# Two instead of three weight buffers, three instead of four slabs, wider LayerNorm tiles and an expanded mask row in an eight-core three-sublayer kernel

## The chip, the cores and the metric

The kernel runs on 8 cores of one Trainium2 chip. Every core works on its own 1,024 of the 8,192 tokens and reads all weights itself; the cores exchange nothing. The metric is the device time in microseconds of the slowest core.

## What is computed

Three sublayers with residuals, each behind a LayerNorm: a feed-forward with grouped 4-bit weights, a projection whose weight is masked in 32x32 blocks, and the feed-forward again (with the same weights).

```python
x = x + 0.5 * ffn(layernorm(x))     # w = qweight * scales + scaled_zeros, one scale per 128 inputs
x = x + attn(layernorm(x))          # w = weight, a 32x32 block is zero where its mask is all zero
x = x + 0.5 * ffn(layernorm(x))
# x: (4, 2048, 4096) f32; all weights 4096 x 4096; ffn(h) = h @ w.T + bias, attn likewise
```

## The kernel before

Each core keeps its 1,024 x 4,096 residual `R` in SBUF in f32 (8 token tiles of 128). The work is six passes, called (sublayer, half): (0,0), (0,1), (1,0), (1,1), (2,0), (2,1). A half is four token tiles, 512 tokens.

**A pass** begins with `emit_apply_transpose`. For each of its four token tiles ScalarE writes the normalised tile in bf16 in four pieces of 1,024 columns into the two buffers `xnb0`, `xnb1` in turn (L265). TensorE transposes each piece in two groups of four matmuls into one of three PSUM banks (L281), and VectorE copies each group into `xnT` (L294). `xnb_guard` makes ScalarE wait until the transposes of the piece that last used the same buffer are done.

**The matmul rounds.** Then come 16 rounds (`emit_mm_round`, index `og`), each for 256 output columns: four quarters of 32 matmuls (L624), each quarter reading one weight slab of 128 x 2,048 bf16 (512 KB) and all of `xnT`'s part, four bias matmuls (L633), and two additions into `R` on VectorE (L665). The slabs are four buffers used in turn (`slots`, L572). `load_q` (L596) brings a quarter's slab from DRAM; quarters 0 and 2 are issued on SP's queue, 1 and 3 on ScalarE's. Each load waits for the matmuls that last read its buffer (`slab_guard`).

**Where weights come from.** In pass (0,0) no slab is loaded: `emit_dq_quarter` makes the feed-forward weights on the chip (TensorE with a diagonal of the scales, ScalarE eviction into a slab, L385), three quarters ahead of their use, and SP writes each slab to the DRAM scratch `scr_f` for the later passes. The same pass reduces the mask to one value per block. During pass (0,1) `emit_attn_q` makes the masked projection weights. There are 128 chunks of 128 x 1,024, nine of them emitted after each round's matmuls. A chunk goes through these steps:

```python
W(g, "g", sWr_a[wslot], wr_a_guard[wslot])   # POOL: the buffer's last write to DRAM has landed
g.dma_start(out=wtb[wslot][:], in_=...)      # L526, f32 in DRAM to bf16 in SBUF
W(v, "v", sWtb[wslot], wtb_load[ch])         # VectorE: the load has landed
ins = v.tensor_tensor(dv, dv, sel, ALU.mult) # L543, four times, 256 columns each
W(s, "s", eV, mult_done[ch])                 # SP
s.dma_start(out=..., in_=wtb[wslot][:])      # L549, to the scratch scr_a
```

The chunk buffers `wtb` are three, used in turn (`wslot = ch % 3`, L520). `sel` reads each value of `bmsel_sb` 32 times in a row.

**What sets the order.** Every engine and queue works through its own list in the order in which the code emits it; semaphores alone link them. VectorE's list in pass (0,1) has, per round: the two additions into `R` (they wait for the round's last matmul), then nine chunks' multiplications, in some rounds LayerNorm statistics (L216). SP's list has the slab loads of quarters 0 and 2 of a round, then the nine chunk writes emitted after that round, then the next round's two slab loads. In pass (2,1) SP also writes a finished token tile of 2 MB to `y` after each of the rounds 8 to 11 is emitted (L780), and four more at the end (L788).

Of the kernel before, what the change touches and what calls it, by code (L numbers as in the profile page):

```python
# [38 lines left out]
def build_nc():  # L39
    nc = bass.Bass("TRN2", target_bir_lowering=False)  # L40
# [214 lines left out]
    def emit_apply_transpose(tiles, mm_guard):  # L255
        blk = BLK()
        for i, t in enumerate(tiles):
            for iq in range(4):
                xb = xnb[iq % 2]

                def f_ap(s, t=t, xb=xb, iq=iq):
# [2 lines left out]
                    W(s, "a", eT, xnb_guard[iq % 2])
                    apply_done[t] = eA.inc(s.activation(  # L265
                        xb[:], bass.AP(R, t * D + 1024 * iq, [[8 * D, 128], [1, 1024]]),
                        AF.Identity, scale=istd[:, t:t + 1], bias=nmi[:, t:t + 1]))
# [2 lines left out]
                for kqh in range(2):  # L270
                    kq = 2 * iq + kqh
# [3 lines left out]
                    def f_tr(t_, t=t, xb=xb, kqh=kqh, kq=kq, b=b):  # L275
# [568 lines left out]
```

How the kernel before makes its waits and increments, by code:

```python
    def dma(self, instr):  # L28
        instr.then_inc(self.h, 16)
        self.n += 16
        return self.n
# [1 line left out]
    def inc(self, instr):  # L33
        instr.then_inc(self.h, 1)
        self.n += 1
        return self.n
# [66 lines left out]
    def W(eng, key, sem, val):  # L103
        if val is None or val <= 0:
            return
        k = (key, id(sem))
        if val > hwm.get(k, 0):
            eng.wait_ge(sem.h, val)
            hwm[k] = val
```

## Time and profile before

| what | us |
|---|---|
| median of 2 runs | 3108.36 (3103.21 to 3113.51) |
| the profiled execution | 3113.38 |
| its span, slowest core (core 3) | 3111.8 |
| spans of the eight cores | 3074.8 to 3111.8 |
| TensorE busy with matmuls (sum) | 1802.4 |
| VectorE, ScalarE, POOL busy | 891.6, 759.7, 204.3 |

The profile is of one execution, on its slowest core; times of instructions are from the span's start. A busy time is a sum over instructions, and a wait is idle time of an engine before an instruction, put down to what released it. Differences are best formed against the profiled execution's own 3113.38 us, and then moved to the median.

### The profile page before, as it was taken

The numbers are of one execution on the slowest core, as the hardware profiler recorded it, in microseconds if no ns is written. First come the engines' busy times: TensorE is split into PE (matmuls) and PEld (weight loads), VectorE is DVE, ScalarE is ACT, GpSimd is POOL, SyncE is SP. The second block draws the span as 40 slices with busy tenths as digits, with TensorE's granted clock in tenths as the row PEclk, the third lists the DMA queues.
The fourth block names the chain that finished last, engine by engine and source line by source line (L and its number), as shares of the span: only waits on it lengthen the run. The fifth ranks groups of instructions, "written<-read, shape, count | busy, mean of one in ns | idle before, by whom it ended". The sixth has DMA issues, their size and how long they took to land.

```text
span 3111.8 us, 37023 instructions; the slowest of 8 cores (3074.8 to 3111.8 us)
## 1 busy us (share of the span) xinstructions
PE 1802.4 (58%) x14785; PEld 1434.6 (46%) x14785; DVE 891.6 (29%) x1604; ACT 759.7 (24%) x752; POOL 204.3 (7%) x392
## 2 busy tenths in 40 slices
PE   0155536546465432324242424899677959996996
PEld 0133324334243322313131324788566848885885
DVE  1633343333433422343333232100223131002000
ACT  0574545546556500000000003200500050004000
POOL 0011111111111001010101000000000000000000
PEclk9997767768777666757666766899798969997998
DMA  7043443433333226465656561455233514552585
GB/s 231 2 99 82 102 95 83 97 93 100 100 89 108 53 61 138 111 139 129 133 127 149 123 143 48 109 143 147 71 101 110 144 46 134 145 144 69 145 248 189
DMA packets 140871, 356.48 MB, mean 115 GB/s; under 512 B 23664, under 2 KB 40224, under 8 KB 138656
## 3 DMA queue, kind: packets, MB, share of 16 engines
q1 hardware_dynamic: 71280, 193.10, 19.7%
q0 software_dynamic: 41200, 67.68, 13.4%
q10 hardware_dynamic: 28224, 93.34, 11.0%
q8 instruction: 121, 1.98, 0.3%
q14 instruction: 46, 0.38, 0.1%
HBM read 304.27 MB, written 83.89 MB: 125 GB/s over the span
## 4 chain that ended last, share of the span: by engine, by line
PE 48%; DMA 20%; ACT 14%; DVE 9%; issue 5%; another core or an unknown queue 2%; SPq 0%; ACTq 0%; DVEq 0%; POOL 0%; POOLq 0%
PE psMM L624 44%; DMA wtb<-wt_t 5%; DMA mb<-mask 5%; ACT L385 4%; DMA slab<-scr_f 4%; ACT L265 4%; ACT xnb L265 3%; DMA scr_a<-wtb 3%; DVE wtb L543 3%; DVE S L434 2%; ACT slab L385 2%; DVE stats L216 2%; PE psMM L633 2%; DMA qbf<-qw 1%
## 5 line engine op out<-in xcount | busy, mean ns | idle before, releaser
L624 PE MATMUL psMM<-slab,xnT 128*128 128x256 bf16 x12288 | 1474.6, 285 | 542.6 <-DMA slab<-scr_f 505.0
L624 PEld LDWEIGHTS psMM<-slab,xnT 128*128 128x128 bf16 x12288 | 1246.6, 102 | 752.3 <-issue 561.4
L665 DVE TENSOR_TENSOR R<-R,psMM 128x512 f32<-128x512 f32 x192 | 123.3, 684 | 1197.7 <-PE psMM L633 1197.7
L385 ACT ACT_TABLE_LOAD x256 | 328.4, 1283 | 388.7 <-PE psDQ L363 384.8
L245 ACT ACT_TABLE_LOAD x24 | 30.8, 1283 | 1206.1 <-DVE mv L238 1206.1
L342 DVE TENSOR_TENSOR diag<-idnh_sb,scl_sb 128x512 bf16<-128x512 bf16 x256 | 172.9, 691 | 357.0 <-PE psDQ L363 356.6
L281 PE MATMUL psDQ<-idn_sb,xnb 128*128 128x128 bf16 x768 | 95.1, 301 | 297.8 <-ACT xnb L265 293.2
L265 ACT ACT_TABLE_LOAD x96 | 123.2, 1283 | 487.6 <-PE psMM L633 448.4
L543 DVE TENSOR_TENSOR wtb<-wtb,bmsel 128x256 bf16<-128x256 bf16 x512 | 178.7, 420 | 202.2 <-DMA wtb<-wt_t 201.8
L281 PEld LDWEIGHTS psDQ<-idn_sb,xnb 128*128 128x128 bf16 x768 | 72.7, 135 | 319.7 <-issue 319.7
L434 DVE TENSOR_REDUCE S<-mb 128x32 bf16<-128x1024 int8 x128 | 153.1, 1216 | 183.1 <-DMA mb<-mask 182.4
L447 PE MATMUL psBM<-S,nbsel_sb 128*128 128x128 bf16 x32 | 8.5, 264 | 326.6 <-DVE S L434 326.6
L294 DVE CAST xnT<-psDQ 128x512 bf16<-128x512 f32 x192 | 123.5, 686 | 116.7 <-PE psDQ L281 116.5
L447 PEld LDWEIGHTS psBM<-S,nbsel_sb 128*128 128x128 bf16 x32 | 3.3, 104 | 331.6 <-issue 331.6
L385 ACT ACTIVATE slab<-psDQ 128x512 bf16<-128x512 f32 x256 | 153.1, 598 | 2.9
L358 PE MATMUL psDQ<-zrow,halfc 1*128 1x512 bf16 x256 | 100.5, 393 | 86.6 <-ACT slab L385 32.1
L216 DVE BATCH_NORM_STATS2 stats<-R 128x6 f32<-128x512 f32 x192 | 116.3, 679 | 61.6 <-DMA R<-x_in 61.1
L313 POOL DMA_DIRECT2D zrow<-zr x128 | 63.5, 496 | 868.5 <-PE psDQ L363 827.7
L265 ACT ACTIVATE xnb<-R,nmi,istd 128x1024 bf16<-128x1024 f32 x96 | 119.3, 1243 | 1.2
L526 POOL DMA_DIRECT2D wtb<-wt_t x128 | 67.6, 528 | 786.5 <-DMA scr_a<-wtb 726.9
L363 PE MATMUL psDQ<-diag,qbf 128*128 128x128 bf16 x1024 | 105.7, 228 | 0.0
L363 PEld LDWEIGHTS psDQ<-diag,qbf 128*128 128x128 bf16 x1024 | 60.0, 100 | 65.0 <-issue 65.0
(28 smaller groups left out, 232.3 us busy)
## 6 DMA issues: line engine op xcount, KB each, us to landing
slab<-scr_f SPq DMA_DIRECT2D x96, 512.0 KB, 4.2
slab<-scr_f ACTq DMA_DIRECT2D x96, 512.0 KB, 4.2
qbf<-qw POOLq DMA_DIRECT2D x128, 256.0 KB, 4.0
scr_f<-slab SPq DMA_DIRECT2D x64, 512.0 KB, 3.4
wtb<-wt_t POOLq DMA_DIRECT2D x128, 256.0 KB, 5.4
scr_a<-wtb SPq DMA_DIRECT2D x128, 256.0 KB, 2.6
slab<-scr_a SPq DMA_DIRECT2D x64, 512.0 KB, 4.2
slab<-scr_a ACTq DMA_DIRECT2D x64, 512.0 KB, 4.5
```

The source lines that it names most:

```text
L216: eV.inc(v.bn_stats(stats6[:, lane + 6 * c: lane + 6 * c + 6], bass.AP(R, t * D + 512 * c, [[8 * D, 128], [1, 512]])))
L265: apply_done[t] = eA.inc(s.activation(xb[:], bass.AP(R, t * D + 1024 * iq, [[8 * D, 128], [1, 1024]]), AF.Identity, scale=istd[:, t:t + 1] ...
L281: ins = t_.matmul(psDQ[:, 512 * b + 128 * j:512 * b + 128 * (j + 1)], xb[:, 128 * (4 * kqh + j):128 * (4 * kqh + j + 1)], idn_sb[:], start ...
L294: dq_free[b] = (eV, eV.inc(v.tensor_copy(dst, src)))
L342: diag_ready[dslot] = (eV, eV.inc(v.tensor_tensor(dst, in0, in1, ALU.mult)))
L358: t_.matmul(psDQ[:, 512 * b:512 * (b + 1)], halfc[:], zrow[zslot][0:1, 512 * h:512 * (h + 1)], start=True, stop=False)
L363: ins = t_.matmul(psDQ[:, 512 * b + 128 * j:512 * b + 128 * (j + 1)], qbf[qslot][:, 512 * h + 128 * j:512 * h + 128 * (j + 1)], diag4[dslo ...
L385: dq_free[b] = (eA, eA.inc(s.activation(dst, srcp, AF.Identity)))
L434: ins = v.tensor_reduce(S1[nt % 2][:, 32 * c:32 * (c + 1)], mbuf[slot].rearrange("p (a b) -> p a b", b=32), axis=AX.X, op=ALU.add)
L543: ins = v.tensor_tensor(dv, dv, sel, ALU.mult)
L624: ins = t_.matmul(psMM[:, 1024 * pg + 256 * tb:1024 * pg + 256 * (tb + 1)], xnT[:, 512 * kt + 128 * tb:512 * kt + 128 * (tb + 1)], arena[s ...
L665: eV.inc(v.tensor_tensor(dst, dst, src, ALU.add))
```

## The change

Four edits, all paid for within the same SBUF.

1. The slab buffers fall from four to three (`arena`, `% 3` in `slots` and in the slot of a dequantised quarter, and the semaphores and guards that belong to them).
2. The chunk buffers `wtb` fall from three to two; the space becomes `bexp0`, 128 x 1,024.
3. A chunk's four multiplications of 256 columns become one copy of 1,024 columns that spreads `bmsel_sb` into `bexp0`, and one multiplication of 1,024 columns with it. The copy stands ahead of the wait for the chunk's load; it waits for the multiplication of the chunk before.
4. `xnb` tiles double to 2,048 columns: two pieces per token tile in place of four, and the buffer alternates with the token tile (`xnb[i % 2]`), so both pieces of a tile use one buffer.

```diff
-    arena = [E(nc.sbuf_tensor(f"slab{i}", [128, 2048], BF16)) for i in range(4)]
-    xnb = [E(nc.sbuf_tensor(f"xnb{i}", [128, 1024], BF16)) for i in range(2)]
+    arena = [E(nc.sbuf_tensor(f"slab{i}", [128, 2048], BF16)) for i in range(3)]
+    xnb = [E(nc.sbuf_tensor(f"xnb{i}", [128, 2048], BF16)) for i in range(2)]
...
-            for iq in range(4):
-                xb = xnb[iq % 2]
+            xb = xnb[i % 2]
+            for kh in range(2):
...
-                    W(s, "a", eT, xnb_guard[iq % 2])
+                    W(s, "a", eT, xnb_guard[i % 2])
                     apply_done[t] = eA.inc(s.activation(
-                        xb[:], bass.AP(R, t * D + 1024 * iq, [[8 * D, 128], [1, 1024]]),
+                        xb[:], bass.AP(R, t * D + 2048 * kh, [[8 * D, 128], [1, 2048]]),
                         AF.Identity, scale=istd[:, t:t + 1], bias=nmi[:, t:t + 1]))
...
-                for kqh in range(2):
-                    kq = 2 * iq + kqh
+                for kq in range(4):
...
-                xnb_guard[iq % 2] = eT.n
+                xnb_guard[i % 2] = eT.n
...
-                    slot = (4 * og + ihq) % 4
+                    slot = (4 * og + ihq) % 3
...
-            wslot = ch % 3
+            wslot = ch % 2
...
             def f_v(v, ch=ch, og=og, hh=hh, wslot=wslot):
+                W(v, "v", eV, bm_final[0])
+                if ch >= 1:
+                    W(v, "v", eV, mult_done[ch - 1])
+                sel = bass.AP(bmsel_sb, 128 * 4 * hh + 8 * og,
+                              [[4096, 128], [128, 4], [1, 8], [0, 32]])
+                c = eV.inc(v.tensor_copy(
+                    bexp[0].rearrange("p (a b c) -> p a b c", b=8, c=32), sel))
+                W(v, "v", eV, c)
                 W(v, "v", sWtb[wslot], wtb_load[ch])
-                W(v, "v", eV, bm_final[0])
-                ins = None
-                for kj in range(4):
-                    kt = 4 * hh + kj
-                    sel = bass.AP(bmsel_sb, 128 * kt + 8 * og,
-                                  [[4096, 128], [1, 8], [0, 32]])
-                    dv = wtb[wslot][:, 256 * kj:256 * (kj + 1)].rearrange(
-                        "p (a b) -> p a b", b=32)
-                    ins = v.tensor_tensor(dv, dv, sel, ALU.mult)
-                mult_done[ch] = eV.inc(ins)
+                mult_done[ch] = eV.inc(v.tensor_tensor(
+                    wtb[wslot][:], wtb[wslot][:], bexp[0][:], ALU.mult))
...
-        slots = [(slab_rr[0] + q) % 4 for q in range(4)]
+        slots = [(slab_rr[0] + q) % 3 for q in range(4)]
...
-               for i in range(3)]
+               for i in range(2)]
+        bexp = [stA.enter_context(nc.sbuf_tensor("bexp0", [128, 1024], BF16))]
```

VectorE at the first chunks of pass (0,1), before. `sWtb0` to `sWtb2` count the landed loads of the three chunk buffers, `eV` is VectorE's own counter:

```order
L665 TENSOR_TENSOR R<-R,psMM 128x2x256
L545 UNCONDITIONAL_BRANCH
L543 TENSOR_TENSOR wtb<-wtb,bmsel 128x256 [waits sWtb0,eV]
L543 TENSOR_TENSOR wtb<-wtb,bmsel 128x256 x3
L545 UNCONDITIONAL_BRANCH
L543 TENSOR_TENSOR wtb<-wtb,bmsel 128x256 [waits sWtb1]
L543 TENSOR_TENSOR wtb<-wtb,bmsel 128x256 x3
L545 UNCONDITIONAL_BRANCH
L543 TENSOR_TENSOR wtb<-wtb,bmsel 128x256 [waits sWtb2]
```

The same place in the changed kernel:

```order
L663 TENSOR_TENSOR R<-R,psMM 128x2x256
L543 UNCONDITIONAL_BRANCH
L537 COPY bexp<-bmsel 128x1024 [waits eV]
L541 TENSOR_TENSOR wtb<-wtb,bexp 128x1024 [waits eV,sWtb0]
L543 UNCONDITIONAL_BRANCH
L537 COPY bexp<-bmsel 128x1024 [waits eV]
L541 TENSOR_TENSOR wtb<-wtb,bexp 128x1024 [waits eV,sWtb1]
L543 UNCONDITIONAL_BRANCH
L537 COPY bexp<-bmsel 128x1024 [waits eV]
L541 TENSOR_TENSOR wtb<-wtb,bexp 128x1024 [waits eV,sWtb0]
```

A chunk's four multiplications (two rows) become a copy and one multiplication; the copy waits for VectorE's own last multiplication, not for the load, and the third chunk already comes back to buffer 0.

POOL at the first chunk loads, before. `sWa0` to `sWa2` count the landed writes of the chunk buffers, `eT` is TensorE's counter:

```order
L526 DMA wtb<-wt_t 128x1024 [waits eT,eV]
L531 UNCONDITIONAL_BRANCH
L526 DMA wtb<-wt_t 128x1024
L531 UNCONDITIONAL_BRANCH
L526 DMA wtb<-wt_t 128x1024
L531 UNCONDITIONAL_BRANCH
L526 DMA wtb<-wt_t 128x1024 [waits sWa0]
```

And in the changed kernel:

```order
L524 DMA wtb<-wt_t 128x1024 [waits eT,eV]
L529 UNCONDITIONAL_BRANCH
L524 DMA wtb<-wt_t 128x1024
L529 UNCONDITIONAL_BRANCH
L524 DMA wtb<-wt_t 128x1024 [waits sWa0]
L529 UNCONDITIONAL_BRANCH
L524 DMA wtb<-wt_t 128x1024 [waits sWa1]
```

The third load now waits for a write, where three went ahead freely before.

ScalarE at the end of the statistics and the first token tile of pass (0,0), in the changed kernel (`eA` is ScalarE's own counter):

```order
L267 UNCONDITIONAL_BRANCH
L264 ACTIVATE xnb<-R,nmi,istd 128x2048 [waits eA]
L267 UNCONDITIONAL_BRANCH
L264 ACTIVATE xnb<-R,nmi,istd 128x2048 [waits eT]
L267 UNCONDITIONAL_BRANCH
L264 ACTIVATE xnb<-R,nmi,istd 128x2048 [waits eA]
```

Before, the same tile had four rows of this kind; the first two waited for no transposes:

```order
L265 ACTIVATE xnb<-R,nmi,istd 128x1024 [waits eA]
L268 UNCONDITIONAL_BRANCH
L265 ACTIVATE xnb<-R,nmi,istd 128x1024
L268 UNCONDITIONAL_BRANCH
L265 ACTIVATE xnb<-R,nmi,istd 128x1024 [waits eT]
L268 UNCONDITIONAL_BRANCH
L265 ACTIVATE xnb<-R,nmi,istd 128x1024 [waits eT]
```

The second piece of every tile now waits for the transposes of the first piece of the same tile.

## Rows read from the trace of the kernel before

**Rows 1.** Windows: us, then busy us (count) per engine, TensorE clock, DMA share, GB/s.

```profile
165.00:1043.00 878.00, 480.56 (x3425) 317.14 (x3422) 330.76 (x406) 486.60 (x516) 132.31 (x252) 0.76 0.38 95
1138.00:1900.00 762.00, 258.76 (x2053) 213.25 (x2051) 236.30 (x619) 5.95 (x8) 65.97 (x125) 0.67 0.57 131
1965.00:2201.00 236.00, 236.00 (x2111) 204.83 (x2112) 19.29 (x30) 5.05 (x4) 0.00 (x0) 0.99 0.53 139
```

**Rows 2.** Waits in 1140 to 1900 us: total us, times, longest us.

```profile
PE psMM L624 <- DMA slab<-scr_f: 503.2, 15, 38.1
```

**Rows 3.** Chain that ended last: start us, us, what; round 0 and round 14.

```profile
1138.03 15.26 PE psMM L624 x128
...
1864.32 15.70 PE psMM L624 x128
```

**Rows 4.** Timeline of one round of pass (0,1): start us, us, engine, instruction [idle before].

```profile
1259.97 4.11 DVE L543 TENSOR_TENSOR wtb<-wtb,bmsel 128x256 bf16<-128x256 bf16 x12
1263.99 0.53 POOL L526 DMA_DIRECT2D wtb<-wt_t  x1 [24.89 <-DMA scr_a<-wtb]
1268.41 1.43 DVE L543 TENSOR_TENSOR wtb<-wtb,bmsel 128x256 bf16<-128x256 bf16 x4 [4.33 <-DMA wtb<-wt_t]
1270.68 2.77 DVE L543 TENSOR_TENSOR wtb<-wtb,bmsel 128x256 bf16<-128x256 bf16 x8 [0.84 <-DMA wtb<-wt_t]
1277.70 1.43 DVE L543 TENSOR_TENSOR wtb<-wtb,bmsel 128x256 bf16<-128x256 bf16 x4 [4.25 <-DMA wtb<-wt_t]
1279.97 1.43 DVE L543 TENSOR_TENSOR wtb<-wtb,bmsel 128x256 bf16<-128x256 bf16 x4 [0.84 <-DMA wtb<-wt_t]
1286.28 1.43 DVE L543 TENSOR_TENSOR wtb<-wtb,bmsel 128x256 bf16<-128x256 bf16 x4 [4.88 <-DMA wtb<-wt_t]
1293.91 15.89 PE L624 MATMUL psMM<-slab,xnT 128*128 128x256 bf16 x128 [35.24 <-DMA slab<-scr_f]
```

**Rows 5.** Landing times of chunk loads, then of chunk writes, all 128 each.

```profile
DMA to landing us min/median/max: 4.0/5.4/9.6
...
DMA to landing us min/median/max: 2.0/2.6/6.9
```

**Rows 6.** Groups by line and shape: busy us, mean ns | idle before.

```profile
L342 DVE TENSOR_TENSOR diag<-idnh_sb,scl_sb 128x512 bf16<-128x512 bf16 x256 | 172.9, 691 | 357.0 <-PE psDQ L363 356.6 <-issue 0.3
L434 DVE TENSOR_REDUCE S<-mb 128x32 bf16<-128x1024 int8 x128 | 153.1, 1216 | 183.1 <-DMA mb<-mask 182.4
L265 ACT ACT_TABLE_LOAD x96 | 123.2, 1283 | 487.6 <-PE psMM L633 448.4 <-PE psDQ L281 37.6
L265 ACT ACTIVATE xnb<-R,nmi,istd 128x1024 bf16<-128x1024 f32 x96 | 119.3, 1243 | 1.2
L245 ACT ACTIVATE istd<-mv 128x1 f32<-128x1 f32 x24 | 4.9, 204 | 0.3
```

**Rows 7.** Timeline, one LayerNorm piece of pass (0,0), and the start of the next.

```profile
127.35 1.24 ACT L265 ACTIVATE xnb<-R,nmi,istd 128x1024 bf16<-128x1024 f32 x1
...
128.73 1.01 PE L281 MATMUL psDQ<-idn_sb,xnb 128*128 128x128 bf16 x8 [1.54 <-ACT xnb L265]
129.43 1.29 DVE L294 CAST xnT<-psDQ 128x512 bf16<-128x512 f32 x2 [1.27 <-PE psDQ L281]
129.90 1.24 ACT L265 ACTIVATE xnb<-R,nmi,istd 128x1024 bf16<-128x1024 f32 x1
```

**Rows 8.** Landing times of slab loads in pass (1,0), then from 2960 to 3020 us.

```profile
DMA to landing us min/median/max: 3.8/4.5/5.2
...
DMA to landing us min/median/max: 5.7/7.9/11.3
```

**Rows 9.** Timeline of pass (2,1), round 8.

```profile
2964.85 0.38 SPq L780 DMA_DIRECT2D y<-R  x1
2968.33 10.65 PE L624 MATMUL psMM<-slab,xnT 128*128 128x256 bf16 x96
2979.92 3.65 PE L624 MATMUL psMM<-slab,xnT 128*128 128x256 bf16 x32 [0.94 <-DMA slab<-scr_f]
```

More of the change, by code:

```diff
@@ L85, in build_nc @@
     sGm = Sem(E(nc.semaphore("sGm")))
-    sArena = [Sem(E(nc.semaphore(f"sAr{i}"))) for i in range(4)]
-    sAr2 = [Sem(E(nc.semaphore(f"sAq{i}"))) for i in range(4)]
+    sArena = [Sem(E(nc.semaphore(f"sAr{i}"))) for i in range(3)]
+    sAr2 = [Sem(E(nc.semaphore(f"sAq{i}"))) for i in range(3)]
     sMb = [Sem(E(nc.semaphore(f"sMb{i}"))) for i in range(2)]
@@ L90, in build_nc @@
     sCst = Sem(E(nc.semaphore("sCst")))
-    sWr3 = [Sem(E(nc.semaphore(f"sWr{i}"))) for i in range(4)]
+    sWr3 = [Sem(E(nc.semaphore(f"sWr{i}"))) for i in range(3)]
     sWr_a = [Sem(E(nc.semaphore(f"sWa{i}"))) for i in range(3)]
@@ L129, in build_nc @@
     diag_guard = [0] * 2
-    wr3_guard = [0, 0, 0, 0]
+    wr3_guard = [0, 0, 0]
     arena_rdy = {}
@@ L146, in build_nc @@
     slab_load = {}
-    slab_guard = [0, 0, 0, 0]
+    slab_guard = [0, 0, 0]
     mm_done = {}
@@ L257, in emit_apply_transpose, with f_ap, f_tr @@
         for i, t in enumerate(tiles):
[L258 to L261 removed]
+            xb = xnb[i % 2]
+            for kh in range(2):
+                def f_ap(s, t=t, xb=xb, kh=kh, i=i):
                     W(s, "a", eV, nmi_done[t])
                     W(s, "a", eA, istd_done[t])
[L264 removed]
+                    W(s, "a", eT, xnb_guard[i % 2])
                     apply_done[t] = eA.inc(s.activation(
[L266 removed]
+                        xb[:], bass.AP(R, t * D + 2048 * kh, [[8 * D, 128], [1, 2048]]),
                         AF.Identity, scale=istd[:, t:t + 1], bias=nmi[:, t:t + 1]))
                 blk.scalar(f_ap)
[L270 to L271 removed]
+                for kq in range(4):
                     b = bank_seq[0] % 3
                     bank_seq[0] += 1
[L275 removed]
+                    def f_tr(t_, t=t, xb=xb, kh=kh, kq=kq, b=b):
                         W(t_, "t", sCst, idn_load[0])
@@ L281, in f_tr, with f_ev @@
                             ins = t_.matmul(psDQ[:, 512 * b + 128 * j:512 * b + 128 * (j + 1)],
-                                            xb[:, 128 * (4 * kqh + j):128 * (4 * kqh + j + 1)],
+                                            xb[:, 128 * (4 * kq + j):128 * (4 * kq + j + 1)],
                                             idn_sb[:], start=True, stop=True)
-                        tr_mm[(t, kq)] = eT.inc(ins)
+                        tr_mm[(t, kh, kq)] = eT.inc(ins)
                     blk.tensor(f_tr)
-                    def f_ev(v, t=t, kq=kq, b=b, i=i, mm_guard=mm_guard):
+                    def f_ev(v, t=t, kh=kh, kq=kq, b=b, i=i, mm_guard=mm_guard):
                         W(v, "v", eT, mm_guard)
-                        W(v, "v", eT, tr_mm[(t, kq)])
-                        dst = bass.AP(xnT, 512 * 4 * kq + 128 * i,
+                        W(v, "v", eT, tr_mm[(t, kh, kq)])
+                        dst = bass.AP(xnT, 512 * (16 * kh + 4 * kq) + 128 * i,
                                       [[32 * 512, 128], [512, 4], [1, 128]])
@@ L387, in emit_dq_quarter @@
             arena_rdy[(og, ihq)] = eA.n
-            slot = (4 * og + ihq) % 4
+            slot = (4 * og + ihq) % 3
             def f_wr(s, og=og, ihq=ihq, slot=slot):
```

## The prediction

> **What bounds the kernel now.** I read the windows first, one per pass. In pass (1,0) TensorE is busy 236.00 of 236.00 us: there the matmuls are the bound. In pass (0,1) it is busy 258.76 of 762 us [rows 1]. The waits of that pass name one line: the round's first matmul waits 15 times, 503.2 us in all, for a slab from DRAM [rows 2]. The landing of a slab takes about 6 us, so the slab is not slow but late. Why it is late stands in the order of SP's list: the slab load of quarter 0 is behind nine chunk writes, and these behind nine multiplications. The timeline of one round shows the whole loop [rows 4]: the additions into R end and the first multiplication starts near 1260.0, the ninth chunk's multiplication ends at 1286.28 + 1.43 = 1287.7, SP issues the chunk's write and behind it the slab load, and the matmuls start at 1293.91. Rounds 0 and 14 start at 1138.03 and 1864.32 [rows 3]: 726.3 us over 14 rounds, 51.9 us each, of which the chunk part is 27.7 us. So one number decides most of this change: how long nine chunks take.
>
> **The chunk ring, before.** The first three chunks lie in their buffers when the round ends: twelve multiplications in 4.11 us, 1.37 us a chunk [rows 4]. The other six must be fetched in the round. A buffer's turn is: multiplication ends, SP writes it, the write lands, POOL issues the load, it lands. I take the turns from the end of one multiplication to the start of the next one in the same buffer:
>
> - chunk 0 ends 1261.4 (1259.97 + 4.11/3), chunk 3 starts 1268.41: 7.0 us. POOL's issue at 1263.99 splits it: 2.6 us for the write with its hand-overs, 4.4 us for the load.
> - chunk 1 ends 1262.7, chunk 4 starts 1270.68: 8.0 us.
> - chunk 3 ends 1269.84, chunk 6 starts 1277.70: 7.9 us.
> - chunk 4 ends 1272.1, chunk 7 starts 1279.97: 7.9 us.
> - chunk 5 ends 1273.45, chunk 8 starts 1286.28: 12.8 us. It is the third transfer pair in flight, and the only bad one.
>
> The landing times say the same: loads 4.0 at the least and 5.4 in the median, writes 2.0 and 2.6 [rows 5].
>
> **The chunk ring, after.** With two buffers only two chunks lie ready and seven must be fetched; chunks 0, 2, 4, 6, 8 share a buffer, so the ninth chunk is four full turns behind the first instead of two behind the third. A turn without its multiplication I take as the mean of the four undisturbed ones, 7.7 us: with two buffers at most one other transfer is in flight beside it, as with those four. The bounds are 7.0 (the least seen) and (3 x 7.7 + 12.8) / 4 = 9.0 (every fourth turn as bad as the worst).
>
> The multiplication of 1,024 columns is not in the trace. Above, it is bounded by the 1,024-column reduction, 1216 ns, one column a step; below, by the nearest shorter one, 512 columns with a repeated operand, 691 ns [rows 6], if two columns go in a step. I take 0.7 us, since its operands are all two-byte and contiguous, which no instruction of this trace has; this is my choice, and the other end is a rival below. The Trainium skill (VectorE: DVE Perf Modes, "What auto-detection actually checks") has this rule: a two-source operation handles two 16-bit elements a cycle if every tensor steps by one, and a repeated element prevents it. The multiplications before repeat an element, so no row here shows the fast case.
>
> The copy into `bexp0` has the same bounds, 0.7 and 1.2 us. It stands ahead of the wait for the load, and VectorE sits idle 4.2 to 4.9 us before most late chunks [rows 4], so it costs nothing there. It is on the path only for the first chunk of a round, behind the additions into R. If that cover went (load already there), it would cost 0.7 us a turn.
>
> Nine chunks after: first copy 0.7, gap 0.1, multiplication 0.7, then four turns of 7.7 + 0.7 = 8.4: 1.5 + 33.6 = 35.1 us, against 27.7: +7.4 us a round. 14 rounds: +104 us. With 7.0: 1.5 + 30.8 = 32.3, +65 us. With 9.0: 1.5 + 38.8 = 40.3, +176 us. What follows in the round (slab load, cold matmuls of 15.9 us) stays; the longer idle time comes at a clock that is already at 0.67 over the pass [rows 1].
>
> **The slabs.** A load is issued when the buffer's last matmuls end. Four buffers leave three quarters of matmuls (3 x 3.65 = 10.95 us) until it is needed, three buffers leave two, 7.3 us. In pass (1,0) loads land in 3.8 to 5.2 us [rows 8]: still hidden, 0 us, and passes (1,1) and (2,0) are alike. Two microseconds of cover are left; a landing of 8 us would stop TensorE. In pass (0,1) SP's loads are late because of the chunks, not for want of a buffer; quarter 3's load, on ScalarE's list, now waits for quarter 0's matmuls, and still has two quarters. In pass (0,0) the eviction into a slab waits for the write of three quarters ago, which is far past: a round takes over 50 us there (878 us for 16 rounds [rows 1]).
>
> The exception is pass (2,1) beside the writes of y. There slabs land in 5.7 to 11.3 us [rows 8]. Quarter 3's load of round 8 is released by the end of round 7, near 2968.3, and its matmuls start at 2979.92 after 0.94 us idle [rows 9]: the cover of 10.95 us was just used up. y's own issue at 2964.85 sits behind quarter 2's load, and moves one quarter later as well, so the collision keeps its shape while the cover shrinks by 3.65 us. Four writes: between +1 and +3.65 us each, I take +3: +12 us (bounds 4 and 15).
>
> **The LayerNorm pieces.** Before, ScalarE sets the pace: 1.28 table load + 1.24 activation [rows 6], 2.55 us a piece with gaps (from 127.35 to 129.90 [rows 7]), 10.2 us a token tile, and TensorE and VectorE fit inside. After, 2,048 columns: from 204 ns for 1 column and 1243 ns for 1,024, 2,048 take 2.28 us; a piece is 1.28 + 2.28 = 3.6 us. Two pieces would be 7.2 us a tile, but both use one buffer: the second waits for the first's 16 transposes. Three groups go at once (4 matmuls in 0.5 us), the fourth needs the first bank, which VectorE frees 1.3 us after the transposes began (0.70 start, 0.65 copy [rows 7]); about 2.0 us, with hand-overs 2.3. A tile: 3.6 + 2.3 + 3.6 = 9.5 us against 10.2. At the end of a pass's tiles four copies are left instead of two, +1.3 us. Net 4 x 0.7 - 1.3 = -1.5 us where ScalarE starts afresh; where it ran ahead during the last matmuls it had two pieces ready (5.1 us) and now one (3.6), -1.1. Six passes: -8 us (bounds: -12; and +8, if the wait lasts until all four copies are done).
>
> **Sum.** 3113.4 + 104 + 12 - 8 = 3221 us for an execution like the profiled one, which lay 5 us above the median: 3216 us, +3.5%.
>
> **Rivals.**
>
> 1. *Two transfers in flight are so much quicker that the loss is small.* For: the least landings, 4.0 and 2.0 us, with 0.6 for hand-overs, give a turn of 6.6 + 0.7 = 7.3 us. Then 1.5 + 29.2 = 30.7, +3.0 us a round, +42 us; all told about 3154 us, within 2%. Against: least values four times in a row.
> 2. *DMA throughput, not buffers, paces the chunks; the change is not slower.* Then nine chunks cost the same transfers with any number of buffers, and the shorter multiplications on the path (three of 1.4 us, first group and two turns) save about 2.5 us a round: -35, -8, +4 gives 3069 us. It decides if the worst turn, 12.8 us, is the queues' pace: six chunks in 23.6 us is 3.9 us each. Against: the DMA engines are busy 0.57 of that pass [rows 1], and turns of 7 to 8 us show slack.
> 3. *VectorE takes one column a step in both new instructions.* 2.5 us for the first chunk and turns of 7.7 + 1.2: 38.1 us, +10.4 a round, +146; about 3258 us. For: every two-source row here runs at that pace. Against: all of them repeat an operand or are f32.
> 4. *Each turn suffers from the other's transfers*, 9.0 as bounded above: +176, about 3288 us. For: the path's loads are mostly over the median.
> 5. *The copy holds up POOL's issue.* If a turn loses the copy's 0.7 us: 4 x 0.7 x 14 = 39, 3255 us. POOL issues 2.6 us after its chunk's multiplication, when the copy (0.1 to 0.8 us after it) is done; only the other buffer's issue can meet it. The Trainium skill (SBUF — State Buffer, "SBUF: two separate sides") says that a VectorE operation that uses both ports locks GpSimd out and delays the descriptors of its DMAs. No row here shows such a pair, as before has no copy from SBUF to SBUF.
> 6. *Three slabs starve the matmul-bound passes.* With landings of 8 us, 0.7 us for each of some 240 loads: +170, near 3385 us. Against: the largest landing outside y is 5.2 us.
>
> **Chances.** Forecast 0.55; rival 1 0.11; 2 0.05; 3 0.12; 4 0.10; 5 0.05; 6 0.02. A measurement of this kernel can tell about 2%, 62 us, from no change. Slower by more: the forecast and rivals 3 to 6, 0.84; within 2%: rival 1 and nearly all of 2, 0.14; faster by more 0.02. The range for 8 in 10: from 3150, which takes in rival 1, to 3292, which takes in rival 4.
>
> **What would show it.** In the profile after: round starts in pass (0,1) about 59 us apart instead of 51.9; nine multiplications of 0.7 us, 8.4 us between every second one; POOL waiting longer for the chunk writes; the one large wait still the slab of quarter 0, some 600 us. LayerNorm tiles 9.5 us apart. Stalls of 3 to 5 us at each write of y. Pass (1,0) unchanged at 236 us. I am wrong if rounds stay under 55 us (turns overlap or shrink), if the multiplication takes 1.2 us, or if TensorE idles in pass (1,0).

## The result, and the profile after

| | before | after |
|---|---|---|
| median of all runs, us | 3110.5 (10 runs) | 3241.83 (11 runs) |
| the profiled execution, us | 3113.38 | 3204.67 |
| its span, us | 3111.8 | 3203.1 (core 1) |
| ratio | 1 | 1.0339, 95% interval 1.0298 to 1.0381 |

The change makes the kernel slower by 3.4%; the forecast was 3216 us, 3.5%. The ratio leaves out executions in which one die ran at a lower clock; they are in the medians, and so the medians are not to be divided. 1.0339 times 3108 is 3214 us.

The windows of the changed kernel, core 1, first most of pass (0,1), then pass (1,0) from its second round on (columns as in [rows 1]):

```profile
1138.00:1990.00 852.00, 237.74 (x1862) 194.81 (x1863) 233.18 (x360) 5.95 (x8) 66.67 (x126) 0.63 0.51 114
2075.00:2294.00 219.00, 219.00 (x1980) 190.99 (x1980) 19.28 (x30) 3.38 (x2) 0.00 (x0) 1.00 0.50 142
```

Pass (1,0) stays full: 219.00 of 219.00 us, as [rows 1] had it. Pass (0,1) now moves 114 GB/s where it moved 131: the DMA queues have less to do, not more. The waits between 1121 and 1990 us name the same line as [rows 2] and nothing new beside it:

```profile
PE psMM L622 <- DMA slab<-scr_f: 615.9, 15, 46.0
```

TensorE's timeline has the round starts that answer to [rows 3]; rounds 0, 1, 2 and 14:

```profile
1120.03 15.82 PE L622 MATMUL psMM<-slab,xnT 128*128 128x256 bf16 x128
1179.66 16.70 PE L622 MATMUL psMM<-slab,xnT 128*128 128x256 bf16 x128 [43.28 <-DMA slab<-scr_f]
1241.00 16.75 PE L622 MATMUL psMM<-slab,xnT 128*128 128x256 bf16 x128 [44.09 <-DMA slab<-scr_f]
...
1959.69 15.83 PE L622 MATMUL psMM<-slab,xnT 128*128 128x256 bf16 x128 [42.66 <-DMA slab<-scr_f]
```

839.7 us over 14 rounds is 60.0 us a round, against 51.9 [rows 3]. One round's timeline, to be laid beside [rows 4] (VectorE's later copies, which stand behind every multiplication, are left out):

```profile
1259.60 0.69 DVE L537 COPY bexp<-bmsel 128x1024 bf16<-128x1024 bf16 x1
1260.46 0.69 DVE L541 TENSOR_TENSOR wtb<-wtb,bexp 128x1024 bf16<-128x1024 bf16 x1 [0.17 <-DVE bexp L537]
...
1262.12 0.69 DVE L541 TENSOR_TENSOR wtb<-wtb,bexp 128x1024 bf16<-128x1024 bf16 x1 [0.17 <-DVE bexp L537]
...
1263.77 0.53 POOL L524 DMA_DIRECT2D wtb<-wt_t  x1 [26.50 <-DMA scr_a<-wtb]
...
1267.91 0.69 DVE L541 TENSOR_TENSOR wtb<-wtb,bexp 128x1024 bf16<-128x1024 bf16 x1 [4.30 <-DMA wtb<-wt_t]
...
1275.86 0.69 DVE L541 TENSOR_TENSOR wtb<-wtb,bexp 128x1024 bf16<-128x1024 bf16 x1 [3.90 <-DMA wtb<-wt_t]
...
1284.98 0.69 DVE L541 TENSOR_TENSOR wtb<-wtb,bexp 128x1024 bf16<-128x1024 bf16 x1 [4.78 <-DMA wtb<-wt_t]
...
1293.60 0.69 DVE L541 TENSOR_TENSOR wtb<-wtb,bexp 128x1024 bf16<-128x1024 bf16 x1 [3.80 <-DMA wtb<-wt_t]
...
1300.72 15.93 PE L622 MATMUL psMM<-slab,xnT 128*128 128x256 bf16 x128 [42.43 <-DMA slab<-scr_f]
```

Chunks 0, 2, 4, 6, 8 use one buffer. From the end of one multiplication to the start of the next in it: 6.8, 7.3, 8.4, 7.9 us, mean 7.6. From the first copy to the end of the ninth multiplication: 34.7 us. The landing times of chunk loads and chunk writes over the whole kernel, to set beside [rows 5]:

```profile
DMA to landing us min/median/max: 3.6/4.8/7.1
...
DMA to landing us min/median/max: 2.0/2.1/4.3
```

The groups by line, for [rows 6]:

```profile
L541 DVE TENSOR_TENSOR wtb<-wtb,bexp 128x1024 bf16<-128x1024 bf16 x128 | 88.6, 692 | 305.2 <-DMA wtb<-wt_t 298.7
...
L264 ACT ACTIVATE xnb<-R,nmi,istd 128x2048 bf16<-128x2048 f32 x48 | 100.6, 2097 | 0.6
L537 DVE COPY bexp<-bmsel 128x1024 bf16<-128x1024 bf16 x128 | 88.7, 693 | 12.7 <-DVE wtb L541 1.4
```

Multiplication and copy of 1,024 columns take 692 and 693 ns. With a repeated operand 256 columns take 420 ns (L543 in the kernel before) and 512 take 691 [rows 6], which is 1.06 ns a column; 1,024 at that pace would be some 1,230 ns, so both new instructions handle about two columns where the old ones handle one. The multiplication that steps by one everywhere runs as the rule of the Trainium skill cited in the prediction (VectorE: DVE Perf Modes) has it. The copy is as fast although it reads each element 32 times; that is the other case in the Trainium skill (Vector Engine (DVE) Microarchitecture Reference, "5.1 Performance modes — why throughput varies by op and dtype"), one element read again and again by a one-source operation within SBUF, with both ports.

The LayerNorm pieces of pass (0,0), for [rows 7]:

```profile
129.60 1.28 ACT L264 ACT_TABLE_LOAD   x1 [2.34 <-PE psDQ L279]
130.90 2.10 ACT L264 ACTIVATE xnb<-R,nmi,istd 128x2048 bf16<-128x2048 f32 x1
133.01 1.28 ACT L264 ACT_TABLE_LOAD   x1
...
133.25 2.11 PE L279 MATMUL psDQ<-idn_sb,xnb 128*128 128x128 bf16 x16 [3.73 <-ACT xnb L264]
...
142.49 2.11 PE L279 MATMUL psDQ<-idn_sb,xnb 128*128 128x128 bf16 x16 [3.72 <-ACT xnb L264]
```

ScalarE idles 2.34 us before the second piece of the tile and not at all before the next tile's first. The same place of two tiles is 9.24 us apart (133.25 to 142.49).

Pass (2,1) beside the writes of y, for [rows 9]:

```profile
3067.53 3.65 PE L622 MATMUL psMM<-slab,xnT 128*128 128x256 bf16 x32 [2.17 <-DMA slab<-scr_f]
3071.65 10.65 PE L622 MATMUL psMM<-slab,xnT 128*128 128x256 bf16 x96
3072.17 0.42 SPq L779 DMA_DIRECT2D y<-R  x1
3083.53 3.65 PE L622 MATMUL psMM<-slab,xnT 128*128 128x256 bf16 x32 [1.23 <-DMA slab<-scr_f]
...
3100.85 3.65 PE L622 MATMUL psMM<-slab,xnT 128*128 128x256 bf16 x32 [2.54 <-DMA slab<-scr_f]
...
3117.62 3.65 PE L622 MATMUL psMM<-slab,xnT 128*128 128x256 bf16 x32 [1.99 <-DMA slab<-scr_f]
```

y is issued just after the start of the round, one quarter later than in [rows 9], and all four rounds stall at quarter 3: 7.9 us in sum on this core. On the eight cores TensorE's stalls in this pass add up to 4.8 to 15.5 us, 9.6 in the mean; before, they were 0 to 2.8, 1.5 in the mean.

**Where the time went, pass by pass.** One core is not enough for this, since the slowest core differs. The table has the mean over the eight cores of each profiled execution, from the start of one pass's matmuls to the start of the next pass's (so it holds the next pass's LayerNorm too); the last column is from the start of (2,1)'s matmuls to the end.

| us | to (0,1) | (0,1) | (1,0) | (1,1) | (2,0) | (2,1) |
|---|---|---|---|---|---|---|
| before | 1123.4 | 820.3 | 275.2 | 335.9 | 274.9 | 262.2 |
| after | 1113.7 | 926.5 | 273.2 | 332.6 | 273.4 | 272.4 |
| difference | -9.7 | +106.2 | -2.0 | -3.3 | -1.5 | +10.2 |
| before, a second execution | 1119.1 | 824.3 | 275.2 | 335.9 | 275.0 | 261.9 |

In sum that is +99.9 us on the mean core; the ratio gives +105, with an interval from 93 to 118. The second execution shows how far two executions of one kernel lie apart: 4 us in the first two stretches, 0.3 us at most in the others.

### The profile page after: what moved, and what is told of

It reads as the page before. It is cut to its first block, busy times and chain, and to the rows that moved or that the text cites. A ratio compares the mean times of both kernels' runs of the same rounds, so it can differ in the third digit from the quotient of the medians.

```text
span 3203.1 us, 36821 instructions; the slowest of 8 cores (3179.4 to 3203.1 us)
## 1 busy us (share of the span) xinstructions
PE 1800.7 (56%) x14785; PEld 1434.1 (45%) x14785; DVE 885.4 (28%) x1348; ACT 679.4 (21%) x656; POOL 204.5 (6%) x392
## 3 DMA queue, kind: packets, MB, share of 16 engines
q0 software_dynamic: 41200, 67.68, 12.5%
q10 hardware_dynamic: 28224, 93.34, 10.2%
## 4 chain that ended last, share of the span: by engine, by line
PE 50%; DMA 23%; DVE 9%; ACT 8%; issue 7%; another core or an unknown queue 2%; SPq 0%; DVEq 0%; ACTq 0%; POOL 0%; POOLq 0%
PE psMM L622 43%; DMA wtb<-wt_t 8%; DMA mb<-mask 5%; DMA scr_a<-wtb 4%; DMA slab<-scr_f 4%; ACT L383 3%; DVE S L432 2%; ACT slab L383 2%; DVE stats L216 2%; PE psDQ L279 2%; ACT xnb L264 2%; PE psMM L631 2%; DVE wtb L541 2%; PE psDQ L361 1%
## 5 line engine op out<-in xcount | busy, mean ns | idle before, releaser
L383 ACT ACT_TABLE_LOAD x256 | 328.4, 1283 | 375.3 <-PE psDQ L361 371.2
L245 ACT ACT_TABLE_LOAD x24 | 30.8, 1283 | 1324.1 <-DVE mv L238 1324.1
L264 ACT ACT_TABLE_LOAD x48 | 61.6, 1283 | 550.0 <-PE psMM L622 457.3
L541 DVE TENSOR_TENSOR wtb<-wtb,bexp 128x1024 bf16<-128x1024 bf16 x128 | 88.6, 692 | 305.2 <-DMA wtb<-wt_t 298.7
L264 ACT ACTIVATE xnb<-R,nmi,istd 128x2048 bf16<-128x2048 f32 x48 | 100.6, 2097 | 0.6
L537 DVE COPY bexp<-bmsel 128x1024 bf16<-128x1024 bf16 x128 | 88.7, 693 | 12.7 <-DVE wtb L541 1.4
```

Of the source, the lines that this page charges most:

```text
L264: apply_done[t] = eA.inc(s.activation(xb[:], bass.AP(R, t * D + 2048 * kh, [[8 * D, 128], [1, 2048]]), AF.Identity, scale=istd[:, t:t + 1] ...
L383: dq_free[b] = (eA, eA.inc(s.activation(dst, srcp, AF.Identity)))
L541: mult_done[ch] = eV.inc(v.tensor_tensor(wtb[wslot][:], wtb[wslot][:], bexp[0][:], ALU.mult))
```

## The experiments

Eleven more kernels, and the kernel before once more. "Round" is the time from one round's matmuls to the next round's, "chunk part" the time from the end of the additions into R to the end of the ninth multiplication, and "slab" from there to the next round's first matmul. All three are means over the fourteen rounds of pass (0,1) that nine chunks follow, on all eight cores: 112 rounds each. In the last three kernels the round is taken from additions to additions, and "slab" has no meaning, since the loads no longer stand behind the chunks.

| kernel | ratio to before, 95% | pass (0,1), mean core | round | chunk part | slab |
|---|---|---|---|---|---|
| before (two executions) | 1 | 820.3, 824.3 | 51.4, 51.6 | 25.6, 25.6 | 7.5, 7.7 |
| after | 1.0339 (1.0298 to 1.0381) | 926.5 | 59.1 | 34.5 | 6.4 |
| two chunk buffers alone | 1.044 (1.0404 to 1.0476) | 963.7 | 61.6 | 37.4 | 6.1 |
| three slabs alone | 1.0026 (0.9983 to 1.0069) | 835.1 | 52.3 | 25.9 | 8.1 |
| two buffers, copy and multiplication | 1.0316 (1.0264 to 1.0369) | 927.4 | 59.0 | 34.3 | 6.5 |
| after, old multiplications | 1.0483 (1.0451 to 1.0515) | 973.0 | 62.4 | 37.8 | 6.4 |
| after, three buffers | 0.9994 (0.9953 to 1.0036) | 829.5 | 52.2 | 26.4 | 7.6 |
| after, alternating by piece | 1.009 (1.0061 to 1.012) | 915.3 | 59.0 | 34.5 | 6.3 |
| three slabs, five buffers | 0.9805 (0.9776 to 0.9833) | 752.9 | 46.5 | 19.4 | 8.4 |
| after by piece, six buffers | 0.9616 (0.9545 to 0.9688) | 745.4 | 46.8 | 18.0 | 10.4 |
| before, early slab loads | 0.9576 (0.9542 to 0.961) | 689.6 | 42.3 | 34.3 | |
| after by piece, three buffers, early loads | 0.9321 (0.9286 to 0.9357) | 662.1 | 41.2 | 33.5 | |
| the same, six buffers | 0.9007 (0.8955 to 0.9058) | 562.8 | 34.1 | 25.3 | |

A buffer's turn, from the end of one multiplication in it to the start of the next, can be split where the write is issued, where it lands, where the load is issued and where that lands. Means over all turns within a round, eight cores, us:

| kernel | write lands after | POOL issues the load after | load lands after | turn |
|---|---|---|---|---|
| two chunk buffers alone | 2.4 | 0.56 | 4.6 | 7.8 |
| after | 2.4 | 0.56 | 4.6 | 7.7 |
| after, old multiplications | 2.5 | 0.56 | 4.6 | 7.9 |
| before (two executions) | 2.7, 2.7 | 0.57, 0.57 | 5.3, 5.3 | 8.8, 8.8 |
| three slabs alone | 2.7 | 0.57 | 5.4 | 8.8 |
| after, three buffers | 3.2 | 0.58 | 5.2 | 9.2 |
| three slabs, five buffers | 3.2 | 0.63 | 6.3 | 10.4 |
| after by piece, six buffers | 3.2 | 0.53 | 6.4 | 10.8 |

The hand-over to POOL stays near 0.6 us; loads and writes land later the more buffers go round.

**Two chunk buffers alone.** On the kernel before:

```diff
-            wslot = ch % 3
+            wslot = ch % 2
...
-               for i in range(3)]
+               for i in range(2)]
```

> The kernel before with one edit: two chunk buffers instead of three (four multiplications of 256 columns kept, four slabs, old LayerNorm pieces). Theory 'turns' (nine chunks cost as many buffer turns as lie between the ninth chunk and the chunks already loaded: four with two buffers, two with three): chunk part 1.4 + 4 x (7.6 + 1.4) = 37.4 us against 27.7, +9.7 us a round over 14 rounds, +136 us, about 3245 us. Rival 'throughput' (the DMA queues pace the chunks, buffers do not matter): within 20 us of before, about 3108 to 3130 us.

Measured: +4.4% (+137 us), chunk part 37.4 us: both as the theory of turns has them (about 3245 us and 37.4 us), and far from the other. One round of its core 5:

```profile
1328.35 2.76 DVE L543 TENSOR_TENSOR wtb<-wtb,bmsel 128x256 bf16<-128x256 bf16 x8
...
1336.90 2.77 DVE L543 TENSOR_TENSOR wtb<-wtb,bmsel 128x256 bf16<-128x256 bf16 x8 [5.79 <-DMA wtb<-wt_t]
...
1344.84 1.43 DVE L543 TENSOR_TENSOR wtb<-wtb,bmsel 128x256 bf16<-128x256 bf16 x4 [5.17 <-DMA wtb<-wt_t]
...
1353.57 1.43 DVE L543 TENSOR_TENSOR wtb<-wtb,bmsel 128x256 bf16<-128x256 bf16 x4 [4.72 <-DMA wtb<-wt_t]
...
1362.38 1.43 DVE L543 TENSOR_TENSOR wtb<-wtb,bmsel 128x256 bf16<-128x256 bf16 x4 [5.06 <-DMA wtb<-wt_t]
```

Four turns of 8.6, 7.9, 8.7 and 8.8 us, each start to start, stand between the first chunk and the ninth. This edit alone is more than the whole loss.

**Three slabs alone.** On the kernel before, all `4` of the slab buffers to `3`:

```diff
-        slots = [(slab_rr[0] + q) % 4 for q in range(4)]
+        slots = [(slab_rr[0] + q) % 3 for q in range(4)]
```

> The kernel before with one edit: three slabs instead of four. Theory: only the four rounds beside the y writes lose, some 6 us (the changed kernel's own stalls there sum to 7.9 us against 1.8), about 3114 us, TensorE never waits for a slab in passes (1,0) and (2,0). Rival 'slabs carry part of the loss': +30 us or more, with the waits in pass (0,1) longer because quarter 3's load waits for quarter 0's matmuls.

Measured: 1.0026, which is +8 us with an interval that holds no change. (The mean core of its profiled execution is 21 us longer than before, at the upper end of that interval.) By passes, (1,0) to (2,0) are level with before (275.0, 336.2, 274.9 us), and the last pass takes 274.0 us against 262.2, +12. Pass (0,1) took 835.1 us. The second look at before was taken for this:

> The kernel before once more, for the spread of pass (0,1) between executions: 820 us on the mean core in the first profile. If this one lies within 5 us of it, the 15 us more that the run with three slabs shows in that pass are real; if it is 8 us or more away, they are spread.

It took 824.3 us in that pass, 4 us from the first. By the bound set there, the extra 11 to 15 us in pass (0,1) are more than spread, though only one execution with three slabs was profiled. They are neither the nothing of the theory nor the 30 us of its rival. Of the 0.7 to 0.9 us a round, about 0.5 is quarter 0's slab, which lands 7.5 us after its issue against 6.9 and 7.1 before. With two chunk buffers the same comparison shows nothing (927.4 us with four slabs; 926.5 with three and LayerNorm some 2 us shorter). What makes the difference is open.

**Two buffers, copy and multiplication.** Edits 2 and 3 of the change without 1 and 4 (some of the lines):

```diff
-            wslot = ch % 3
+            wslot = ch % 2
...
+                c = eV.inc(v.tensor_copy(
+                    bexp[0].rearrange("p (a b c) -> p a b c", b=8, c=32), sel))
```

> The kernel before with two of the edits: two chunk buffers, and copy plus one multiplication. Four slabs and the old LayerNorm pieces stay. Theory: chunk part 34.3 us as in the changed kernel; pass (0,1) as long as there plus 2.5 us for the old LayerNorm pieces; in all the changed kernel without its -14 for LayerNorm and without its +6 beside the y writes: about 3215 us. If the third slab had carried part of the loss in pass (0,1), it would be 3200 us or less.

Measured 1.0316: 3206 us by 3108, with a chunk part of 34.3 us. Pass (0,1) takes 927.4 us, the changed kernel's 926.5 nearly to the microsecond; the +106 of that pass are these two edits.

**After, old multiplications.**

```diff
-                c = eV.inc(v.tensor_copy(
-                    bexp[0].rearrange("p (a b c) -> p a b c", b=8, c=32), sel))
...
-                mult_done[ch] = eV.inc(v.tensor_tensor(
-                    wtb[wslot][:], wtb[wslot][:], bexp[0][:], ALU.mult))
...
+                    ins = v.tensor_tensor(dv, dv, sel, ALU.mult)
+                mult_done[ch] = eV.inc(ins)
```

> The changed kernel with the four old multiplications in place of copy and one multiplication; two chunk buffers stay. Theory: each of the four turns on the path is 0.7 us longer (1.40 against 0.69) and the first two chunks are 0.3 us shorter: chunk part about 37 us against the changed kernel's 34.4, +2.7 us a round, +38 us, near 3245 us. Rival 'the copy holds up POOL or costs what it saves': no difference, or faster than the changed kernel, 3210 us or less.

Measured 1.0483, some 3258 us, pass (0,1) 973.0 us: 46 us longer than after, chunk part 37.8. The copy and single multiplication earn 36 us (two buffers, 963.7 to 927.4) to 46 us. The rival in which the copy holds POOL up has nothing to stand on at this depth: with and without the copy POOL issues its load 0.56 us after the write has landed, and the load lands 4.6 us later. (The copy can make an issue longer all the same; see the last section.)

**After, three buffers.** The expanded mask lies in the idle `xnb0` to make room:

```diff
-            wslot = ch % 2
+            wslot = ch % 3
...
-        bexp = [stA.enter_context(nc.sbuf_tensor("bexp0", [128, 1024], BF16))]
+        bexp = [xnb[0][:, 0:1024]]
```

> The changed kernel with three chunk buffers again; the expanded mask lies in the first half of xnb0, which is idle in pass (0,1). Theory 'turns': chunk part 3 x 1.66 + 2 turns with 0.7 us shorter multiplications, about 27 us, round starts about 51.5 us apart; with +6 for the slabs and -10 for LayerNorm about 3095 us, a bit faster than before. Rival 'copy and multiplication lose time themselves': rounds stay at 55 us or more, 3150 us or more.

Measured 0.9994, about 3106 us, against the 3095 expected: the loss is gone, but there is no gain. The rounds are 52.2 us, so the rival with 55 us or more falls. The chunk part is 26.4 us, as the expected 27; but the kernel with three slabs and the old multiplications has 25.9, and against that the copy and single multiplication cost 0.5 us. Three ready chunks at 1.66 us instead of 1.37 cost 0.9 us, two turns with shorter multiplications give back 1.4, and in each of these two turns the write lands 0.5 us later (3.2 us against 2.7). Why it does is not shown. At this depth the edit pays nothing.

**After, alternating by piece.**

```diff
-            xb = xnb[i % 2]
             for kh in range(2):
+                xb = xnb[kh]
...
-                xnb_guard[i % 2] = eT.n
+                xnb_guard[kh] = eT.n
```

> The changed kernel with the two wide buffers alternating by piece, not by token tile, so that the second piece no longer waits for the first one's transposes. Theory: ScalarE alone sets the pace, 2 x 3.40 = 6.8 us a tile instead of 9.24; 4 tiles, 6 passes, about -50 us against the changed kernel, near 3155 us. Rival: VectorE's eight copies (5.2 us) and three PSUM banks hold the tile at 8 us or more, -25 us or less.

Measured 1.009, which is 2.4% below after, some 77 us: more than expected. In its timeline the same place of two pieces is 3.41 us apart, and ScalarE never waits:

```profile
131.33 2.12 PE L280 MATMUL psDQ<-idn_sb,xnb 128*128 128x128 bf16 x16 [1.41 <-ACT xnb L265]
...
134.74 2.11 PE L280 MATMUL psDQ<-idn_sb,xnb 128*128 128x128 bf16 x16 [1.29 <-DVE xnT L293]
...
138.14 2.11 PE L280 MATMUL psDQ<-idn_sb,xnb 128*128 128x128 bf16 x16 [1.29 <-DVE xnT L293]
```

A tile takes 6.8 us against 9.24. Against after, the stretch to pass (0,1) is 20 us shorter, pass (0,1) 11, the three after it 10.9, 9.3 and 10.6, and the last 2.9: 65 us on the mean core. The 77 us come from two ratios and are uncertain by some 16 us, so the passes account for them.

**Three slabs, five buffers.** Beside the edits for three slabs:

```diff
-            wslot = ch % 3
+            wslot = ch % 5
```

> The kernel before with three slabs and five chunk buffers (the slab's space). Theory 'turns': the ninth chunk is one turn behind the fourth, 5.5 + 8 to 10 + 1.4 = 15 to 18 us for the nine chunks against 25 on the average core, -7 to -10 us a round, 2985 to 3020 us. Rival 'throughput' (3 us and more a chunk however many are in flight): chunk part stays at 22 us or more, 3080 us or more.

Measured 0.9805, about 3047 us: a gain of 61 us and not 90 to 120. The chunk part is 19.4 us, above the 15 to 18 of the theory of turns and below the rival's 22. One turn is on the path, as the theory counts, but its price was too low: chunk 8 starts 12.6 us after the end of chunk 3, where 8 to 10 were expected (5.5 + 12.6 + 1.4 = 19.5 us). The slab takes 8.4 us now, against 7.5 to 7.7.

**After by piece, six buffers.** The chunk buffers rise to six, three of them in the idle halves of the LayerNorm tiles, which alternate by piece as above:

```diff
+        wtb = wtb + [XH(xnb[0], 1), XH(xnb[1], 0), XH(xnb[1], 1)]
+        bexp = [XH(xnb[0], 0)]
```

> The changed kernel with LayerNorm pieces alternating by piece and six chunk buffers: three of their own and three in the idle halves of the LayerNorm tiles, the expanded mask in the fourth half. Theory 'turns': chunks 0 to 5 lie ready, three are one turn behind the first three, VectorE's 9 x 1.66 = 15 us becomes the bound: chunk part about 16 us, -10 us a round against the 26.6 with three buffers; 3106 - 75 - 140, about 2890 us. Rival 'throughput': with five buffers 19 us were measured; if six give 19 again, about 2930 us.

Measured 0.9616, about 2989 us: slower than both numbers. The chunk part is 18.0 us, nearer to the rival's 19 than to 16, since the one turn on the path, from chunk 2 to chunk 8, is 12.5 us long without its multiplication. The round did not get shorter than with five buffers, 46.8 us against 46.5, for the slab takes 10.4 us instead of 8.4. The end of a round on core 0, one of the longer ones:

```profile
1321.34 0.69 DVE L556 TENSOR_TENSOR wtb<-wtb,xnb 128x1024 bf16<-128x1024 bf16 x1 [1.81 <-DMA wtb<-wt_t]
...
1322.51 1.32 SPq L609 DMA_DIRECT2D slab<-scr_f  x2
...
1335.44 4.99 PE L637 MATMUL psMM<-slab,xnT 128*128 128x256 bf16 x32 [32.13 <-DMA slab<-scr_f]
```

SP issues the slab load at 1322.5, right after the ninth chunk, and it lands near 1335.3, 12.8 us later, beside the refills. In the mean over all rounds quarter 0's slab lands after 9.8 us here, with 3.3 chunk loads issued meanwhile; with five buffers after 7.8 us, before after 6.9, and in the changed kernel after 5.8 with 1.0. What the chunks gain the slab loses. The DMA queues are not the bound: they are busy 0.63 of the time between 1138 and 1700 us (core 1), and the run with early loads below has them at 0.81 with the same six buffers and rounds of 34.1 us. Nine chunks and then a slab, one behind the other, each slower the more is in flight beside it, make the 46.8 us.

**Early slab loads.** On the kernel before; the next round's first three loads are emitted ahead of the chunks:

```diff
             emit_mm_round(0, 1, og, xnT_gate)
+            if og < 15:
+                emit_mm_round(0, 1, og + 1, xnT_gate, loads_only=True)
             emit_attn_q(9 * (og + 1))
```

> The kernel before, with the next round's first three slab loads of pass (0,1) emitted ahead of the nine chunks, not behind their writes. Theory 'the slab is late because SP's list has it behind the chunk writes': TensorE starts the next round at once, and the pass is paced by VectorE's list, additions 1.3 + nine chunks in three turns of some 10 us, about 31 us a round against 50.3; -19 us over 14 rounds, about 2840 us. Rival 'slab loads and chunk transfers then collide': more than 42 us a round, 3000 us or more.

Measured 0.9576, about 2976 us, between the theory's 2840 and the rival's 3000. Right in kind, wrong in size: rounds of 42.3 us, where the rival drew its line. Round starts on core 0:

```profile
1538.24 16.75 PE L629 MATMUL psMM<-slab,xnT 128*128 128x256 bf16 x128 [25.84 <-DMA slab<-scr_f]
1581.09 15.82 PE L629 MATMUL psMM<-slab,xnT 128*128 128x256 bf16 x128 [25.57 <-DMA slab<-scr_f]
```

TensorE runs one round ahead, but the load for the round after that stands behind the current round's chunk writes on SP's list, so it still waits 25 us, and the nine chunks beside slab loads take 34.3 us and not 25.6: a turn is 11.0 us long and not 8.8.

**All together, three buffers; and six.** The runs "after, three buffers" and "after by piece, six buffers" with the early loads, both alternating by piece.

> The changed kernel with three chunk buffers (mask expansion in the idle xnb0), LayerNorm pieces alternating by piece, and the early slab loads. Theory: 3106 (three buffers) - 75 (as the piece alternation gave) - 290 (early loads, 29 us a round), about 2745 us, faster than both kernels. Rival: collisions as in the run with early loads alone, above 2900 us.

> The same with the early slab loads. Theory: TensorE works beside the chunks, and the round is as long as nine chunks and four slabs take the DMA queues, 42 us with three buffers; with six some 33 us: about 2760 us. Rival 'the queues are already full with three buffers': 40 us a round again, 2860 us or more.

Measured 0.9321 and 0.9007, about 2897 and 2799 us. The first missed its 2745 us by 150 and came out where its rival was (collisions, above 2900): rounds of 41.2 us, turns of 11.4. The second is within 40 us of its own 2760: pass (0,1) takes 562.8 us, with rounds of 34.1 us for the expected 33. Both beat both kernels. The window of the latter, core 5, has the DMA queues busy for 0.81 of the time, where [rows 1] had 0.57:

```profile
1138.00:1700.00 562.00, 295.33 (x2292) 238.52 (x2290) 258.30 (x413) 38.93 (x32) 71.50 (x123) 0.74 0.81 178
```

## Why the prediction was right, point by point

- **What bounds.** Right. Pass (0,1) carries 106 us of the change; the one long wait in it is still that for quarter 0's slab, 615.9 us.
- **Turns.** Right in mechanism and size: 7.6 us measured for 7.7, with the multiplication 8.3 for 8.4; chunk part 34.5 us on eight cores, 34.7 in the round shown, for 35.1. The two-buffer kernel and the one with three put back show it from both sides. The reason for leaving the 12.8 us turn out of the price holds too: with three buffers a turn takes 8.8 us in the mean, with two 7.7.
- **Sum of the pass, +104.** Measured +106.2, but by two errors that cancel, and so in part by luck. The 27.7 us before were one round of the slowest core; the mean of eight cores is 25.6 us in both executions, so the chunk part grew by 8.9 us a round and not 7.4. "What follows in the round stays" failed the other way: with two buffers being refilled the matmuls follow the ninth chunk after 6.4 us instead of 7.5 to 7.7. The round grew by 7.6 us, where 7.4 were forecast.
- **Multiplication and copy, 0.7 us.** Right, 692 and 693 ns. Rival 3 falls. The copy is hidden except at the ready chunks, where it costs 0.69 us plus a gap of 0.17 each. The prediction charged it to the first only; the second's delays only its own buffer.
- **Slabs in the matmul-bound passes, 0.** Right: 275.0, 336.2, 274.9 us with three slabs; in the changed kernel slabs of pass (1,0) land within 5.3 us, and TensorE never stalls in (1,0) and (2,0) on any core. Rival 6 falls.
- **Slabs in pass (0,1), 0.** Not settled. With three chunk buffers 11 to 15 us, with two none.
- **Slabs beside y, +12.** The mechanism is right, y and the stalls moved as described. TensorE's stalls grew by 8.1 us in the mean of eight cores (9.6 against 1.5), the mean core's last pass by 10.2, in the kernel with three slabs alone by 11.8: inside the bounds of 4 and 15. The single stall is shorter than the 3 to 5 us named as a sign: 1.2 to 2.5 us on core 1.
- **LayerNorm, -8.** Right in kind: the wait for the first piece's transposes is 2.34 us for 2.3, and a tile takes 9.24 us for 9.5, because the activation of 2,048 columns takes 2.10 and not 2.28 us. The stretches of (1,0), (1,1) and (2,0) gained 6.8 us together, about 2.3 each; over six that would be -14, outside the lower bound of -12. The straight line from one column to 1,024 overstated each further column.
- **Rivals 1 and 2.** Least landings did not become the rule: medians are 4.8 and 2.1 us, between the least and those of before, and this is allowed for in 7.6 us. Throughput decides nothing here: the queues moved less after (114 GB/s for 131), and two chunk buffers alone lose 4.4%. Rival 5 falls with the old multiplications' run, rival 4 with the mean turn of 7.7 us, where it needed 9.0.

## What to carry to other kernels

When buffers go round between a load, a compute step and a write, count the full turns that lie on the path of the last piece and price one turn from landing times; saving compute inside the turn did not pay for a lost buffer here (+139 to +143 us in pass (0,1) for the buffer, -36 to -46 for the compute). A turn has no fixed price: it rose from 7.7 us with two buffers to 10.8 with six. Before giving depth, look at what stands behind the pieces in the issuing queue: moving three loads ahead of nine writes was worth more (4.2%) than five buffers (2.0%), and together with six buffers and alternation by piece it was worth 9.9%. Take base numbers from several cores and rounds: the one round read before the change had a chunk part of 27.7 us, the mean is 25.6.

## What the runs showed of the hardware beside this

- Landing depends on how much is in flight. Medians of the eight cores for chunk loads are 4.6 to 4.8 us with two buffers going round, 5.1 to 5.9 with three, 6.7 to 7.2 with five and 7.2 to 7.9 with six; for chunk writes 2.0 to 2.5, 2.3 to 3.0, 4.2 to 4.9 and 5.0 to 5.7. With six buffers and early loads they are 8.8 to 10.3 and 6.8 to 7.7 us.
- A VectorE copy within SBUF can hold up the issue of a DMA on POOL. An issue of a chunk load takes 527 ns. In the kernel before and in the one with the old multiplications none of 1,024 (all eight cores) takes over 600 ns; after, 3 do, with three buffers and the copy 77, with six 135, with six and early loads 180. Every one of them runs beside a copy into the expanded mask and ends 116 to 128 ns after that copy. On core 0 of the run with six buffers:

```profile
1314.40 1.00 POOL L539 DMA_DIRECT2D wtb<-wt_t  x1 [3.48 <-DMA scr_a<-wtb]
1314.59 0.69 DVE L552 COPY xnb<-bmsel 128x1024 bf16<-128x1024 bf16 x1
```

  1315.40 us less 1315.28 is the 0.12 us. It depends on when the two meet: a copy that begins 0.22 us or more after the issue leaves it at its length. So rival 5 had a real mechanism and no price here: the long issues lose 0.2 to 0.4 us in the mean, and in the changed kernel 280 of 1,024 issues overlap a copy, but only 3 are longer.
- An activation of f32 from SBUF costs 1243 ns for 1,024 columns and 2097 ns for 2,048: from these two, 0.83 ns for a further column and 0.39 us besides; one column takes 204 ns (L245). The table load of 1283 ns stands before every activation, so wide ones save it: LayerNorm has 96 loads before, 48 after.
- TensorE's granted clock was 0.99 to 1.00, its level of 2.4 GHz, in pass (1,0) of both kernels while all eight cores were at matmuls ([rows 1] and the window of core 1 above), and 0.63 over pass (0,1) of the changed kernel, where idle stretches of 43 us lie between the rounds.
